# Attention keys turned as three parts and repeated through DRAM, maxima sent to the queries as rows by DMA

## The chip, the cores and the metric

One core of one Trainium2 chip runs the whole program: TensorE (PE, its weight loads PEld), VectorE (DVE), ScalarE (ACT), GpSimd (POOL) and SyncE (SP), which issues the DMAs. The metric is the device time of one execution in microseconds. Before the change it is 1216.41 us, the median of three runs (1214.39 to 1217.43).

## The reference

The kernel computes two layers on 8 batches of 512 tokens of width 128: attention and a slot mixture of experts, then a differential attention and a block with grouped attention and eight routed experts. Only the attention of the first layer is touched by the change. It has 16 heads of 8 channels, normalises keys and queries per head, and is causal:

```python
k = _layernorm((x @ Wk).reshape(b, t, h, s), kln_w, kln_b)
q = _layernorm((x @ Wq).reshape(b, t, h, s), qln_w, qln_b)
dot = jnp.einsum('bqhs,bkhs->bhqk', q, k) * scale
dot = jnp.where(causal, dot, -jnp.inf)
attn = jax.nn.softmax(dot, axis=-1)
out = jnp.einsum('bhqk,bkhs->bqhs', attn, v).reshape(b, t, e)
return out @ Wo + bo
```

## The kernel before

The stages follow one another: projection of q, k, v; slot experts; the first attention; then the second layer. The slot experts' last step, 32 sums of experts ("out" items), is mixed into the start of the attention stage. The attention stage works in 32 groups of four heads (8 batches, four groups each). Scores must be as exact as fp32 while the matmuls run in bf16, so q and k are each split into three bf16 parts, and the contraction has 64 rows per head (QL): six products of parts in rows 0 to 47, and two rows, at MAX_AT = 48, in which the negated maximum of the query's row, as two bf16 parts, meets ones in the key.

A group goes through these items. The letters are those of the code.

- nk, nq, nv, nb (once a batch, GpSimd, `normed` L777): normalising and splitting into parts in the padded tiles ks and qs, 64 columns a head; nv copies values, nb adds a bias. In the first round nb also clears kp (L817).
- K, Q (TensorE, `through_bank_6` L1917): eight transposes each of 128x128 bf16 into PSUM bank 6. ScalarE copies the bank to kt or qt1 (`turned` L1547). For K, SP then copies two halves of 64 rows from kt to kp by DMA (`spread_keys` L632, DMA at L643), so that the rows of the other head of a pair stay zero.
- q (eight units, `scores_q` L1875): scores with queries as rows, with the causal mask added by a matmul (L1886). A unit is one tile of 128 queries and one pair of heads, 128 to 512 keys wide. VectorE takes negated maxima of each unit (`max_q`, L1109) and after the eighth writes them as two bf16 columns into qs (`max_rows` L1112).
- Z: the queries are turned once more, with the maxima in them, into qt2 by eight transposes.
- k (eight units, `scores_k` L1890): scores with keys as rows, the maximum already subtracted. ScalarE takes the exponential (`expo`, L1562), GpSimd zeroes the diagonal blocks (m, L774).
- pv (four, `weigh_values` L1902): fp32 matmuls with the values into bank 7. ScalarE copies the sums to ot (`out_T`, L1568). O turns them back through bank 6 (L1951), VectorE divides by the sums (`normalise` L1120).
- A and W (every fourth group): the tokens are turned and multiplied with Wo (L1949), VectorE adds the residual (L1131 and after).

Bank 6 holds one of K, Q, Z, O, A, W at a time: each waits for the copy-out of the one before it. The q and k units share three pairs of PSUM banks in turn: each waits for the maximum or exponential of the third unit before it.

The order is written out by hand as due times in `OF_GROUP`, `OF_BATCH` and `OF_LAST_GROUP` (L158 to L162), in units of an eighth of a group. Every engine goes through the items that concern it in the order of these times. A round of the loop has two batches, 64 units. Items due before AHEAD = 16.5 are put 64 units later, into the round before, so a first round ahead of the loop holds just these, together with the 32 out items (`OUT_FROM`, `OUT_STEP`). Then come three loop rounds and a last one. The order within a round is a plain sort; a round ends with the items due latest, and the engines then jump.

SP goes through the same order in one queue. In the first round it also stages, after the last out item of a batch, the combination weights of the batch two further on (`stage_comb`, L626, 1 MB each).

## Time and profile before

The profiled execution took 1214.47 us, of which 1212.7 us are its span from the first to the last instruction; the clock granted to TensorE was 0.907 of full speed on average.

| engine | busy, us | share of the span | instructions |
|---|---|---|---|
| PE | 976.9 | 81% | 6564 |
| DVE | 723.9 | 60% | 1527 |
| ACT | 623.9 | 51% | 1158 |
| POOL | 573.4 | 47% | 641 |

The attention stage runs from about 245 to 656 us. In rows of the trace the first number is the start or the busy time, the engine's name stands before the line of the code, then come the operation, what it writes and reads, and its shape; brackets hold the idle time before it and what ended that. DMA issues stand on SPq. A matmul's duration holds its whole passage through the array, so what one costs is seen from the start of the next. PEclk 1.00 is 2.4 GHz, 0.50 is 1.2 GHz.

### The profile page before, as it was taken

To read this page: it belongs to the slowest core of one execution; us is meant where nothing else is said; L and a number is where in the kernel's file an instruction comes from. 1 tells how busy PE (TensorE), PEld (TensorE's weight loads), DVE (VectorE), ACT (ScalarE), POOL (GpSimd) and SP (SyncE) were. 2 spreads that over 40 slices of the span, in tenths; PEclk is the share of its full clock that TensorE was granted. 3 is DMA by queue.
4 is the path that set the end of the run, shared out by engine and by line. 5 is a ranking of instruction groups with operands and counts; after the bars stand their busy time and mean duration, and the time that the engine had idled before them with its cause. 6 is when DMAs were issued, how large, how long until landed. Compare 5 with 4: busy or idle time off the path is not lost.

```text
span 1212.7 us, 20812 instructions
## 1 busy us (share of the span) xinstructions
PE 976.9 (81%) x6564; PEld 633.8 (52%) x6564; DVE 723.9 (60%) x1527; ACT 623.9 (51%) x1158; POOL 573.4 (47%) x641
## 2 busy tenths in 40 slices
PE   7699989988998998999994855677966658887880
PEld 4355544486555555555552633444644337866770
DVE  6677781036776776777773699987544542432244
ACT  6555554414876876877873633347644442223310
POOL 3300009362665665666222377962255525566461
PEclk9899999999999999999997878789877878887885
DMA  4011111352101101101101950001010021122108
GB/s 129 14 57 69 69 70 52 121 177 67 28 20 28 27 19 28 26 20 27 28 10 44 155 143 0 1 1 35 17 39 31 19 74 53 59 73 78 32 16 221
DMA packets 67229, 66.01 MB, mean 54 GB/s; under 512 B 6562, under 2 KB 60268, under 8 KB 65104
## 3 DMA queue, kind: packets, MB, share of 16 engines
q1 hardware_dynamic: 56784, 55.64, 17.0%
q0 software_dynamic: 4608, 6.64, 1.7%
q10 hardware_dynamic: 5760, 2.70, 0.9%
q8 instruction: 48, 0.79, 0.3%
q14 instruction: 29, 0.24, 0.1%
HBM read 29.94 MB, written 29.51 MB: 49 GB/s over the span
## 4 chain that ended last, share of the span: by engine, by line
PE 42%; DVE 16%; issue 6%; another core or an unknown queue 4%; ACT 4%; POOL 2%; DMA 1%; ACTq 1%; SPq 0%; DVEq 0%; POOLq 0%
PE banks L2113 6%; PE banks L1912 6%; PE banks L2121 6%; PE banks L1884 5%; PE banks L1898 5%; PE banks L1938 3%; PE banks L2043 2%; PE banks L1886 2%; PE banks L2062 2%; DVE B_mneg L1109 2%; DVE D_ao L1262 2%; PE banks L1951 1%; DVE D_dmx L1215 1%; DVE D_pr L1225 1%
## 5 line engine op out<-in xcount | busy, mean ns | idle before, releaser
L1109 DVE TENSOR_REDUCE B_mneg<-banks 128x2 f32<-128x256 f32 (+3 forms) x256 | 208.5, 824 | 76.6 <-PE banks L1886 68.0
L1562 ACT ACTIVATE B_pt<-banks 128x1024 f32<-128x1024 f32 (+3 forms) x256 | 178.7, 708 | 72.2 <-PE banks L1898 67.9
L774 POOL TENSOR_SCALAR_AFFINE_SELECT B_pt<-B_pt 128x512 f32<-128x512 f32 x128 | 81.2, 635 | 170.2 <-ACT B_pt L1562 161.2
L1884 PE MATMUL banks<-B_kp,B_qt 128*128 128x384 bf16 (+3 forms) x512 | 126.0, 300 | 1.8 <-DVE B_mneg L1109 0.7
L954 POOL DMA_INDIRECT y_dram<-F_yo,F_ide x80 | 81.1, 1014 | 92.4 <-DVE F_yo L1417 71.0
L1898 PE MATMUL banks<-B_qt,B_kp 128*128 128x256 bf16 (+3 forms) x512 | 112.0, 301 | 10.0 <-issue 5.1
L1706 ACT ACTIVATE F_gh<-banks 128x512 f32<-128x512 f32 (+1 forms) x96 | 47.8, 527 | 119.5 <-PE banks L2113 76.4
L913 POOL DMA_INDIRECT rows_dram<-F_xs,F_rowi x64 | 64.5, 1008 | 87.8 <-DVE F_xs L1293 42.7
L1886 PE MATMUL banks<-B_mask_q,B_identb 128*128 128x128 bf16 x512 | 101.8, 219 | 0.0
L1912 PE MATMUL banks<-B_pt,B_vp 128*32 128x512 f32 (+3 forms) x1024 | 95.5, 445 | 1.4 <-ACT B_ot L1568 0.7
L2121 PEld LDWEIGHTS banks<-F_gw,F_gh 128*128 128x128 f32 x640 | 77.7, 199 | 1.4
L1417 DVE TENSOR_TENSOR F_yo<-banks,F_she 128x512 f32<-128x512 f32 (+1 forms) x24 | 14.5, 603 | 107.0 <-PE banks L2121 90.6
L1553 ACT COPY B_qt<-banks 128x1024 bf16<-128x1024 bf16 x64 | 64.6, 1009 | 26.6 <-PE banks L1938 25.7
L2121 PE MATMUL banks<-F_gw,F_gh 128*128 128x128 f32 x640 | 78.2, 281 | 0.0
L2043 PE MATMUL banks<-D_qk 128*128 128x512 f32 x128 | 75.3, 675 | 0.0
L1884 PEld LDWEIGHTS banks<-B_kp,B_qt 128*128 128x128 bf16 x512 | 49.8, 97 | 35.4 <-DVE B_mneg L1109 7.2
L1633 ACT ACTIVATE D_pr<-banks,D_dmx 128x512 f32<-128x512 f32 x64 | 44.2, 691 | 45.0 <-DVE D_dmx L1215 41.2
L899 POOL TENSOR_TENSOR D_prodv<-D_gex,D_q 128x64 f32<-128x64 f32 (+7 forms) x64 | 60.2, 984 | 14.2 <-ACT D_gex L1679 10.3
L1512 ACT ACTIVATE C_ec<-banks,C_nmax 128x512 f32<-128x512 f32 x68 | 47.0, 697 | 38.1 <-DVE C_nmax L1055 36.5
L1215 DVE TENSOR_REDUCE D_dmx<-banks 128x1 f32<-128x512 f32 x64 | 43.8, 685 | 37.9 <-remote 19.0
L2113 PE MATMUL banks<-F_xh,F_w1h 128*128 128x512 f32 (+1 forms) x96 | 44.4, 462 | 26.1 <-issue 21.7
L746 POOL CAST B_identb<-ident 128x128 bf16<-128x128 f32 x1 | 0.3, 290 | 137.2 <-ACT C_comb L1505 137.2
(269 smaller groups left out, 2270.5 us busy)
## 6 DMA issues: line engine op xcount, KB each, us to landing
comb_dram<-C_comb SPq DMA_DIRECT2D x8, 1024.0 KB, 3.8
C_cst<-comb_dram SPq DMA_DIRECT2D x8, 1024.0 KB, 4.8
B_kp<-B_kt SPq DMA_DIRECT2D x64, 128.0 KB, 2.4
rows_dram<-D_zeros SPq DMA_DIRECT2D x8, 650.0 KB, 16.5
F_xe<-rows_dram SPq DMA_DIRECT2D x8, 650.0 KB, 3.9
C_w<-w_in SPq DMA_DIRECT2D x16, 256.0 KB, 2.9
y_dram<-D_zeros SPq DMA_DIRECT2D x2, 2048.0 KB, 18.1
F_gw<-mw_in SPq DMA_DIRECT2D x16, 256.0 KB
```

The source lines that it names most:

```text
L774: g.affine_select(out=w, in_=w, compare_op=ALU.is_ge, fill=0.0, base=0, pattern=[[0, G], [1, P]], channel_multiplier=-1).then_inc(B_md, 1)
L954: pool.indirect_dma_start(out=y_dram[:, :], out_offset=bass.IndirectOffsetOnAxis(ap=ide[:, par, m:m + 1], axis=0), in_=yo[:, par, m, :], i ...
L1109: v.tensor_reduce(mneg[:, g % 2, qt, 2 * hp:2 * hp + 2], banks2[pair_of_banks(item)][:, :, 0:(qt + 1) * P], X, ALU.max, negate=True).then_ ...
L1553: a.copy(dst, bank[6][:] if kind == "A" else bank[6][:].bitcast(BF16)).then_inc(B_me, 1)
L1562: a.activation(pt[:, 2 * hp:2 * hp + 2, PT_AT[kt]:PT_AT[kt] + w], banks2[pair_of_banks(item)][:, :, 0:w], ACT.Exp).then_inc(B_ex, 1)
L1884: t_.matmul(dst, qt1[:, g % 2, hp, qt * P:(qt + 1) * P], kp[:, g % NG, hp, h, 0:(qt + 1) * P], start=True, stop=False)
L1886: ins = t_.matmul(banks2[ring][:, h, qt * P:(qt + 1) * P], identb[:], mask_q[:], start=False, stop=True)
L1898: ins = t_.matmul(dst, kp[:, g % NG, hp, h, kt * P:(kt + 1) * P], qt2[:, g % 2, hp, kt * P:T], start=True, stop=True)
L1912: ins = t_.matmul(bank[7][SL * r:SL * r + SL, kt * P:T], vp[:, g // NG, kt, SL * h:SL * h + SL], pt[:, r, PT_AT[kt]:PT_AT[kt] + T - kt * P ...
L2043: t_.matmul(bank[2 + (n - 1) % 3][:], qk[:, b % 2, h, t * P:(t + 1) * P], qk[:, b % 2, 2 + h, :], start=True, stop=True).then_inc(D_sf, 1)
L2113: ins = t_.matmul(bank[m][:, 0:n * P], w_[:, e, m * P:(m + 1) * P], x_[:, e, n0 * P:(n0 + n) * P], start=(i == 0), stop=(i == 2))
L2121: ins = t_.matmul(bank[4 + alt][:, t * D:(t + 1) * D], gh[:, alt, m, t * P:(t + 1) * P], gw2[:, e, m, :], start=(m == 0), stop=(m == NJ - 1))
```

## The change

Keys are kept as three parts of 8 channels a head (24 columns in place of 64), so that a group of four heads has 96 columns and turns in four transposes. SP writes the 96 rows to DRAM (item K), waits until they are there, and reads them back six times with repeats into the rows of kp where each part belongs (a new item R: six DMAs). The rows of ones in kp are written once by DMA at the start. The maxima go into a small tile mq of eight columns a tile, Z turns only that in four transposes, ScalarE copies eight rows, and SP sends them by four DMAs into the rows of qt where Q had left zeros. Thus qt has four slots and serves both q and k units; qt2 is gone. The clearing of ks on GpSimd goes. All due times are set anew. The core of the diff:

```diff
-PART_AT = ((slice(0, 3), slice(3, 6, 2), 4), (slice(2, 5), slice(1, 6, 4), 0))
+PART_AT = ((slice(0, 3), slice(3, 5), 5), (slice(0, 1), slice(1, 2), 2))
+PARTS = (6, 3)
+PART_RUNS = ((0, 3), (3, 2), (5, 1))
...
-OF_GROUP = {"q": (-0.6, 0.4, 2.0, 3.3, 3.7, 4.1, 5.1, 7.0), "k": (11.4, 12.4, 14.3, 15.3, 16.3, 17.6, 18.6, 19.0),
-            "m": (14.8, 17.1, 18.4, 20.4), "pv": (15.8, 18.7, 21.9, 22.3), "K": (-8.7,), "Q": (-4.0,), "Z": (9.9,), "O": (24.1,)}
-OF_BATCH = {"nk": (-34.0, -33.6, -32.8, -31.3, -26.6, -26.3, -23.3), "nq": (-23.1, -20.0, -19.0, -17.6, -16.5, -15.4, -13.6),
-            "nv": (-8.1,), "nb": (-13.5,)}
-OF_LAST_GROUP = {"A": 27.2, "W": 29.7}
+OF_GROUP = {"q": (-1.5, -0.2, 1.6, 3.0, 3.4, 4.2, 6.4, 6.9), "k": (14.9, 15.2, 16.8, 18.1, 18.8, 19.1, 19.5, 21.3),
+            "m": (16.0, 18.8, 22.4, 23.5), "pv": (18.3, 22.5, 23.5, 24.4), "K": (-11.5,), "R": (-7.6,), "Q": (-4.6,), "Z": (9.9,),
+            "O": (26.6,)}
+OF_BATCH = {"nk": (-37.9, -33.1, -31.8, -29.9, -28.4, -25.8, -24.5), "nq": (-24.3, -21.3, -14.4, -12.1, -10.9, -9.1, -7.2),
+            "nv": (-6.6,), "nb": (-7.0,)}
+OF_LAST_GROUP = {"A": 31.1, "W": 32.2}
...
-OUT_FROM, OUT_STEP = -8.6, 0.61
+OUT_FROM, OUT_STEP = -8.6, 0.7
...
             sp.wait_ge(B_kz, 1)
+            for r in range(2):
+                sp.dma_start(kp[QL * r + MAX_AT:QL * r + MAX_AT + 2, :, :, r, :].rearrange("p g a t -> p (g a) t"),
+                             onesb[0:2, :].unsqueeze(1).broadcast_to([2, NG * 2, T])).then_inc(B_ko, 16)
...
-                    for r in range(2):
-                        rows = slice(QL * r, QL * r + QL)
-                        sp.dma_start(kp[rows, g % NG, :, r, :], kt_[rows, g % 2]).then_inc(B_kp[g % NG], 16)
...
+                    elif kind == "K":
+                        sp.wait_ge(B_me, B_ROUNDS.passed("misc", it, ahead, "K", g, 0))
+                        sp.dma_start(keys_dram[slot].rearrange("a r p t -> (a r p) t"),
+                                     kt_[0:G * PARTS[1] * HD, g % 2, :]).then_inc(B_kw[slot], 16)
...
+                    elif kind == "R":
+                        sp.wait_ge(B_kw[slot], 16 * B_ROUNDS.passed(f"K{slot}", it, ahead, "K", g, 0))
+                        sp.sem_inc(turns, 1)
+                        sp.wait_ge(B_s2, B_ROUNDS.passed("k", it, ahead, "k", g - NG, 7))
+                        for r in range(2):
+                            for at_, parts in PART_RUNS:
+                                rows = slice(QL * r + at_ * HD, QL * r + (at_ + parts) * HD)
+                                sp.dma_start(kp[rows, slot, :, r, :], keys_dram[slot, :, r, 0:parts * HD, :].rearrange("a p t -> p a t")
+                                             ).then_inc(B_kp[slot], 16)
...
+                    elif kind == "Z":
+                        sp.wait_ge(B_me, B_ROUNDS.passed("misc", it, ahead, "Z", g, 0))
+                        for h in range(G):
+                            rows = slice(QL * (h % 2) + MAX_AT, QL * (h % 2) + MAX_AT + 2)
+                            sp.dma_start(qt[rows, slot, h // 2, :], mt[2 * h:2 * h + 2, g % 2, :]).then_inc(B_mr[g % 2], 16)
...
             g.memset(qs[:], 0.0)
-            own.link(g.memset(ks[:], 0.0))
+            g.memset(onesb[:], 1.0)
...
-                    rows = qs[:, g // NG, :, :].rearrange("p t (h s) -> p t h s", s=QL)[:, :, G * (g % NG):G * (g % NG) + G, :]
+                    rows = mq[:, g % 2].rearrange("p t (h a) -> p t h a", a=2)
...
-                        act.wait_ge(B_kp[(g - 2) % NG], 32 * B_ROUNDS.passed(f"K{(g - 2) % NG}", it, item in EARLY, "K", g - 2, 0))
-                    a.copy(dst, bank[6][:] if kind == "A" else bank[6][:].bitcast(BF16)).then_inc(B_me, 1)
+                        act.wait_ge(B_kp[(g - 2) % NG], 96 * B_ROUNDS.passed(f"K{(g - 2) % NG}", it, item in EARLY, "K", g - 2, 0))
+                    rows = slice(0, {"K": G * PARTS[1] * HD, "Z": 2 * G}.get(kind, P))
+                    src = bank[6][:] if kind == "A" else bank[6][rows, :].bitcast(BF16)[:, 0:2 * T if kind == "Q" else T]
+                    a.copy(dst, src).then_inc(B_me, 1)
...
-                        pe.wait_ge(B_me, B_ROUNDS.passed("misc", it, item in EARLY, "Z", g, 0))
+                        pe.wait_ge(B_mr[g % 2], 64 * B_ROUNDS.passed(f"Z{g % 2}", it, item in EARLY, "Z", g, 0))
...
+                            if kind == "K":
+                                k = G * PARTS[1] * HD
+                                ins = t_.transpose(halves[0:k, cols], ks[:, g // NG, t, (g % NG) * k:(g % NG + 1) * k], identb[:])
+                            elif kind == "Z":
+                                ins = t_.transpose(halves[0:2 * G, cols], mq[:, g % 2, t, :], identb[:])
...
             pe.wait_ge(B_const, 1)
+            pe.wait_ge(B_ko, 32)
             pe_round(-1, True)
```

## Rows read from the trace of the kernel before

**Rows 1.** Busy time by stretch: PE, PEld, DVE, ACT, POOL, PEclk, DMA share, GB/s.
```profile
300.00:600.00 300.00, 285.81 (x2914) 163.40 (x2910) 217.97 (x376) 231.86 (x324) 183.63 (x232) 1.00 0.10 24
```
**Rows 2.** Timeline of one group: start, duration, engine, line, operation, [idle before].
```profile
399.90 0.66 PE L1951 MATMUL banks<-ident,B_ot 128*128 128x128 f32 x4
400.39 0.38 PE L1898 MATMUL banks<-B_qt,B_kp 128*128 128x256 bf16 x2
...
401.38 0.62 PE L1938 MATMUL banks<-B_identb,B_qs 128*128 128x128 bf16 x8 [0.16 <-DVEq L1131]
401.84 0.27 PE L1884 MATMUL banks<-B_kp,B_qt 128*128 128x256 bf16 x1
...
404.48 0.61 PE L1938 MATMUL banks<-B_identb,B_qs 128*128 128x128 bf16 x8
405.24 1.01 ACT L1553 COPY B_qt<-banks 128x1024 bf16<-128x1024 bf16 x1
...
409.48 1.06 PE L1912 MATMUL banks<-B_pt,B_vp 128*32 128x512 f32 x8
410.48 0.66 PE L1951 MATMUL banks<-ident,B_ot 128*128 128x128 f32 x4
```
**Rows 3.** DMA issues on SP by line: ns min/median/max; time to landing; one small DMA.
```profile
L643 SPq DMA_DIRECT2D B_kp<-B_kt x64: 590/598/1137, 247.6 to 614.7; - x64
DMA to landing us min/median/max: 2.3/2.4/3.9
...
L626 SPq DMA_DIRECT2D C_cst<-comb_dram x8: 328/333/424, 227.9 to 277.4; - x8
...
D_lnc<-lnc_in SPq DMA_DIRECT2D x1, 2.0 KB, 1.7
```
**Rows 4.** Groups by line, 320 to 600 us: busy, mean ns, idle before and releaser.
```profile
L1568 ACT COPY B_ot<-banks 128x512 f32<-128x512 f32 x24 | 13.9, 581 | 0.0
L774 POOL TENSOR_SCALAR_AFFINE_SELECT B_pt<-B_pt 128x512 f32<-128x512 f32 x98 | 62.2, 635 | 99.9 <-ACT B_pt L1562 91.2 <-PE banks L1912 3.0 <-POOL B_qs L802 2.9
```
**Rows 5.** Timeline of the stage's start, on POOL, PE and SP.
```profile
239.02 6.92 POOL L817 MEMSET B_kp<- 128x8192 bf16 x1 [19.37 <-PE banks L1822]
...
245.43 1.01 PE L1938 MATMUL banks<-B_identb,B_ks 128*128 128x128 bf16 x8 [1.06 <-ACT C_eo L1537]
246.59 8.42 PE L1855 MATMUL banks<-C_eo,C_cst 128*128 128x128 f32 x64
...
256.36 4.73 PE L1855 MATMUL banks<-C_eo,C_cst 128*128 128x128 f32 x40 [0.90 <-DMA C_cst<-comb_dram]
...
251.47 0.34 SPq L626 DMA_DIRECT2D C_cst<-comb_dram  x1
```
**Rows 6.** Timeline of PE over the first turn of the loop.
```profile
384.12 0.66 PE L1951 MATMUL banks<-ident,B_ot 128*128 128x128 f32 x4
...
385.51 0.66 PE L1951 MATMUL banks<-ident,B_atok 128*128 128x128 f32 x4 [0.29 <-DVEq L1131]
386.84 1.16 PE L1949 MATMUL banks<-wo,B_aT 128*128 128x128 f32 x8 [0.68 <-ACT B_aT L1553]
390.59 0.39 PE L1898 MATMUL banks<-B_qt,B_kp 128*128 128x256 bf16 x2 [2.59 <-issue]
```
**Rows 7.** Timeline of the stage's end: last q unit, its first k unit, last residual.
```profile
634.05 0.39 PE L1884 MATMUL banks<-B_kp,B_qt 128*128 128x512 bf16 x1
...
639.63 0.61 PE L1898 MATMUL banks<-B_qt,B_kp 128*128 128x512 bf16 x2 [0.28 <-ACT B_pt L1562]
...
655.51 0.69 DVE L1137 TENSOR_TENSOR x<-banks,x 128x512 f32<-128x512 f32 x1 [4.01 <-PE banks L1949]
```
**Rows 8.** Busy time by stretch at the start and the loop turn, columns as in rows 1.
```profile
246.00:247.00 1.00, 0.85 (x7) 0.61 (x5) 0.00 (x0) 0.52 (x1) 0.00 (x0) 0.50 0.00 0
...
248.00:249.00 1.00, 1.00 (x7) 1.00 (x7) 0.33 (x1) 0.00 (x0) 0.00 (x0) 0.62 0.03 8
...
388.00:390.00 2.00, 0.00 (x0) 0.00 (x0) 1.57 (x5) 0.00 (x0) 0.00 (x0) 1.00 0.00 0
```

More of the change, by code:

```diff
@@ L181 @@
     "m": lambda x: x[0] == "m", "pv": lambda x: x[0] == "pv", "ot": lambda x: x[0] == "pv" and x[2] == NT - 1,
+    "Z0": lambda x: x[0] == "Z" and x[1] % 2 == 0, "Z1": lambda x: x[0] == "Z" and x[1] % 2 == 1,
     "rows": lambda x: x[0] == "q" and x[2] == 7, "misc": lambda x: x[0] in "KQZOAW",
@@ L477, in build @@
         B_kp = [sem(f"B_kp{i}") for i in range(NG)]
+        B_kw = [sem(f"B_k_written{i}") for i in range(NG)]
+        B_mr, B_ko = [sem("B_max_rows_even"), sem("B_max_rows_odd")], sem("B_kp_ones")
         B_s1, B_mx, B_m = sem("B_scores_q"), sem("B_max"), sem("B_max_in_q")
@@ L628, in _ @@
                 stage_comb(b)
-            key_skips = [Skip(B_ROUNDS, sp, B_kp[g], f"K{g}", 32) for g in range(NG)]
+            key_skips = [Skip(B_ROUNDS, sp, B_kp[g], f"K{g}", 96) for g in range(NG)]
+            write_skips = [Skip(B_ROUNDS, sp, B_kw[g], f"K{g}", 16) for g in range(NG)]
+            max_skips = [Skip(B_ROUNDS, sp, B_mr[i], f"Z{i}", 64) for i in range(2)]
             sp.wait_ge(B_kz, 1)
+            for r in range(2):
+                sp.dma_start(kp[QL * r + MAX_AT:QL * r + MAX_AT + 2, :, :, r, :].rearrange("p g a t -> p (g a) t"),
+                             onesb[0:2, :].unsqueeze(1).broadcast_to([2, NG * 2, T])).then_inc(B_ko, 16)
@@ L650, in _ @@
             for g in range(NG):
[L651 removed]
+                sp.wait_ge(B_kp[g], 96 * (2 * (B // 2 + 2) - 1))
             sp.sem_inc(B_end, 1)
@@ L802, in normed @@
                             own.link(g.tensor_copy(parts[:, :, at_], flat.unsqueeze(2).broadcast_to(
-                                [P, NT * H, len(range(6)[at_]), HD])))
+                                [P, NT * H, at_.stop - at_.start, HD])))
                         elif step == 4:
-                            own.link(g.tensor_tensor(flat, flat, parts[:, :, 2], ALU.subtract))
+                            own.link(g.tensor_tensor(flat, flat, parts[:, :, PART_AT[n][0].start], ALU.subtract))
                         else:
-                            g.tensor_tensor(parts[:, :, PART_AT[n][2]], flat, parts[:, :, 5], ALU.subtract).then_inc(ready, 1)
+                            g.tensor_tensor(parts[:, :, PART_AT[n][2]], flat, parts[:, :, PART_AT[n][1].start],
+                                            ALU.subtract).then_inc(ready, 1)
                             pool.wait_ge(ready, it * 2 + (2 * ahead + b + 1))
@@ L1114, in max_rows @@
                     dve.wait_ge(B_mx, B_ROUNDS.passed("q", it, item in EARLY, "q", g, i))
[L1115 to L1118 removed]
+                    rows = mq[:, g % 2].rearrange("p t (h a) -> p t h a", a=2)
+                    own.link(v.tensor_copy(rows[:, :, :, 0], mneg[:, g % 2, :, :]))
+                    v.tensor_tensor(rows[:, :, :, 1], mneg[:, g % 2, :, :], rows[:, :, :, 0], ALU.subtract).then_inc(B_m, 1)
                 def normalise(g):
@@ L1583, in act_round @@
                     elif kind in ("K", "Q", "Z", "A"):
-                        turned(item, {"K": kt_[:, g % 2].rearrange("p a t -> p (a t)"), "Q": qt1[:, g % 2].rearrange("p a t -> p (a t)"),
-                                      "Z": qt2[:, g % 2].rearrange("p a t -> p (a t)"), "A": aT[:]}[kind])
+                        turned(item, {"K": kt_[0:G * PARTS[1] * HD, g % 2, :], "Q": qt[:, g % NG].rearrange("p a t -> p (a t)"),
+                                      "Z": mt[0:2 * G, g % 2, :], "A": aT[:]}[kind])
                         if first:
@@ L1932, in through_bank_6 @@
                             pe.wait_ge(B_ks if kind == "K" else B_qs, batches(item))
-                        src, halves = ks if kind == "K" else qs, bank[6][:].bitcast(BF16)
-                        for hp in range(2):
-                            c0 = ((g % NG) * 2 + hp) * P
-                            for t in range(NT):
-                                k = (hp * NT + t) * P
-                                ins = t_.transpose(halves[:, k:k + P], src[:, g // NG, t, c0:c0 + P], identb[:])
+                        halves = bank[6][:].bitcast(BF16)
+                        for t in range(NT):
+                            cols = slice(t * P, (t + 1) * P)
+                            if kind == "K":
[3 more added lines that the diff above has]
+                                ins = t_.transpose(halves[0:2 * G, cols], mq[:, g % 2, t, :], identb[:])
+                            else:
+                                for hp in range(2):
+                                    c0 = ((g % NG) * 2 + hp) * P
+                                    ins = t_.transpose(halves[:, hp * T + t * P:hp * T + (t + 1) * P],
+                                                       qs[:, g // NG, t, c0:c0 + P], identb[:])
                         ins.then_inc(B_mf, 1)
```

50 lines of the change are left out of this document (24 added, 26 removed).

## The prediction

> **What bounds the kernel now.** Read the busy shares by stretch first, then one group of the attention stage in order of time, then the places where that order is broken: its start, its loop turns, its end. In the 300 us that hold most of the stage TensorE is busy 95% at full clock, ScalarE 77%, VectorE 73%, GpSimd 61%, DMA 10% [rows 1]. A group goes by in 10.58 us, from one O turn to the next (399.90 to 410.48), with short waits only: the turn of the maxima (Z, 401.38) comes 0.16 late behind bank 6, which O left 1.48 us before [rows 2]. So TensorE's issue sets the pace, and bank 6, through which K, Q, Z and O all go, is next in line. The reader is to see that this is no free gain: whatever takes work off TensorE is worth it only if the new order keeps TensorE fed.
>
> **The change, part by part.** The sum is made against the profiled execution, 1214.47 us (1212.7 of them span), 1.94 below the median 1216.41.
>
> *Turns.* K goes from eight transposes to four, Z from eight to four. Eight take 0.46 us (401.38 to 401.84 [rows 2]), so 0.057 a pass of 128 columns, and the change takes 0.46 us off each of 32 groups: at most 14.7 us in all, if nothing else is late.
>
> *What is late next in a group.* I count the new order of items by time within a period: k2, q2, Z, k3, pv0, O, k4, q3, k5, Q, q4, k6, q5, K, k7, q6, pv1, q0, k0, q7, k1, pv2, q1, pv3. The four users of bank 6 now stand close together. O holds the bank 1.48 us from its start [rows 2]; TensorE reaches Q after O's own 0.49 (399.90 to 400.39) and k4, q3, k5, which are 4+6+4 passes, 0.80 together: Q waits about 0.2. Q's copy starts 0.76 after its transposes (404.48 to 405.24) and takes 1.01, so K may start some 1.85 after Q; between them stand Q's 0.46 and q4, k6, q5 (8+2+8 passes, 1.03): K waits about 0.4. Per group -0.46, -0.16 for the old wait at Z, +0.6: nothing left. In the eight groups with A and W, VectorE's residual makes TensorE wait in other places anyway, and I let 0.2 stand for each, -2 us in all. Bounds: no new wait, -0.46 in 28 groups, -13; waits for the three pairs of score banks on top, +0.3 each (twice what Z waits now), +8. I take -2: the spacing in bank 6 is read from rows directly, the bank pairs are not.
>
> *DMA chain of the maxima.* Behind Z come a copy, four DMA issues of SP and their landing, before k0 may start. An issue takes 0.33 to 0.60; landings are 1.7 for 2 KB and 2.4 for 128 KB [rows 3]. From Z's start: 0.22 and 0.3 to the copy's start, up to 0.8 behind an exponential, 0.58 for a copy of 512 columns (B_ot's length [rows 4]), three issues 1.0 to 1.8, landing 1.7 to 2.4: 3.8 to 6.1 us. From Z to k0 TensorE has Z itself (0.23), pv0 and pv1 of up to 1.0 each (409.48 [rows 2]) and the items between, about 6.8 with the waits above. Hidden, with 0.7 to 3 to spare; if not, the k units and behind them the pv of the group stand still. On SP, Z stands behind R's wait for the write of K and R's six issues (2.0 to 3.6); K's write lands some 3.7 us after K is turned, its repeats end near the time Z's copy ends, and 0.3 of delay fits the margin. R's other wait, for k7 of four groups before, is over by then, and so is that of ScalarE's K copy for the repeats of two groups before; behind that copy stand the exponentials.
>
> *Costed at nothing.* ScalarE's copies fall from 1.01 to about 0.58 twice a group; ScalarE was waiting for TensorE. GpSimd's key splits are shorter, and the 6.92 us clearing of ks goes; GpSimd waits 91 us in the stretch for exponentials [rows 4] and before the clearing of kp for a matmul, so neither ends a path. If its cover went, the mask ahead of pv0 would gain at most one such step.
>
> *Start of the stage.* TensorE now waits, ahead of its first item, for the ones that DMA writes into kp, and these wait for kp's clearing. That ends at 239.02 + 6.92 = 245.94 [rows 5]; a second issue and a landing later it is 248.1 to 249.0, where K0 started at 245.43 and the first expert sum at 246.59. Behind TensorE's wait stand all 32 expert sums. Then SP: R0 waits for K0's write and issues six DMAs before it stages batch 2. K0's copy ends near 250, its write lands near 252.5, the issues end at 254.5 to 256.1; batch 2 was staged at 251.47 and its sums began 256.36 [rows 5]. The same 4.9 later gives 259.4 to 261.0: +3.0 to +4.6. Four K turns of 0.23 less come back. I take +3, bounds +1 (if later idle swallows some) and +5.
>
> *Loop turns.* Items due before 16.5 belong to the next round. In the old order O, k4, q1, A, W end a round; from O (384.12) over A (385.51) and W (386.84) to the first matmul after the jump (390.59) it is 6.47 us, with k4 and q1 inside [rows 6]. In the new order pv3 of group 7 falls at 80.4 and O, A, W at 82.6, 87.1, 88.2, all behind the last early item: O now waits in the open for the copy of its input (0.3 and 0.58), and k4 and q1 (8 passes, 0.46) no longer fill a wait. +1.3 at each of three turns: +4, bounds +2 and +5.
>
> *End of the stage.* Between q7 of the last group (634.05) and its k0 (639.63) [rows 7] a copy shrinks by 0.43, Z by 0.23, and four issues and a landing come in: +2.1 to +3.6. About 1.5 us of k1, k2 and two pv now stand behind q7, not before it, so that q7 comes earlier by that: +0.6 to +2.1. I take +1.
>
> Sum: -2 + 3 + 4 + 1 = +6, 1220.5 against the profiled execution, 1222 at the level of the median.
>
> A rule that speaks against the change: at the first expert sums, after TensorE had waited, the granted clock is 0.50, the lower level of 1.2 GHz, until about 249 [rows 8]. The Trainium skill (TensorE: Matmul & The Clock Gate, section "HAM oscillation — how this bites in real kernels") says that waits repeated at each turn of a loop make the array start cold each time. At the old loop turn the clock stayed at 1.00 through 2.59 us of idle, so the trace does not bear it out there; the longer turn might.
>
> **The rivals.** (1) TensorE keeps the whole saving: the new order was free of waits at Q and K, because other items slip in between. Then -13 to -14.7; with the lower bounds of the three serial places, 1 + 2 + 0.6, that is 1205 to 1207 at the median's level, with the values taken above 1210 to 1211; I write 1208. For it: TensorE is the bound. Against: a transpose through bank 6 cannot start before the last one is copied out, and O, Q and K stand within 1.9 units of eight. (2) The gain in the groups covers the serial costs: half of 0.46 in 28 groups, -6.5, against +8: 1218; no change to be told. (3) The maxima come late: each group's k0 waits for DMA. It decides from the point where copy to landing passes the margin of 0.7; with 0.60 an issue and the 3.9 us landing seen once [rows 3], the chain is 7.6 against 6.8; 0.5 a group in 30 groups is 15 us on top of the sum: 1237. Against: the median landing is 2.4. (4) The clock falls at the three turns: 3 us at half speed each, 1.5 lost, +4.5: 1226. The rule above is beside this one; the chance is small as the old turn kept its clock.
>
> **How the numbers follow.** Forecast 0.43 (own range 1217 to 1226), rival 1 0.19, rival 2 0.22, rival 3 0.08, rival 4 0.08. What a measurement can tell from no change is about 0.3%, 3.6 us: 1212.8 to 1220. Faster is rival 1 and a little of 2: 0.20. Slower is the forecast without its lowest part, rivals 3 and 4: 0.53. The rest, 0.27, is no change. The range must reach into rivals 1 and 4 and leaves out most of rival 3 and the low half of rival 1: 1206 to 1234.
>
> **What would show it.** In the trace after: TensorE's first item of the stage near 248.5 and batch 2's sums near 260; a PE idle ahead of O at three loop turns, and 1.3 us more from the last pv to the first matmul of the next round; O to O still between 10.3 and 10.7 us, with waits of Q on VectorE's drain and of K on ScalarE's copy; k0 never waiting for B_qt by DMA; the last residual some 3 to 9 us after 655.51. A period near 10.1 makes rival 1 right, k0 waiting on DMA rival 3, a clock of 0.50 behind the turns rival 4. A start that isn't later, or turns that aren't longer, would make the forecast wrong at those steps.

## The result, and the profile after

The changed kernel takes 1235.58 us (median of 10 runs), the kernel before 1215.59 beside it: ratio 1.0148, 95% interval 1.0109 to 1.0187. Slower was forecast, but at +6 us; it is +20, and the time lies just above the range that was given, 1206 to 1234.

The two profiled executions (1214.47 and 1236.83 us) are compared from the clearing of the keys' buffer kp, where the attention stage begins, to the last residual: 239.02 to 655.51 before [rows 5, 7], 241.81 to 673.41 after, so 416.5 against 431.6 us, +15.1. The other 7.3 us between the two profiles stand outside the stage: 2.8 ahead of it, 4.5 behind it. They are not of the change as far as the runs show. The stretch ahead took 239.0 us in the kernel before and 238.4 in experiment 4, with the change, at a mean granted clock of 0.98; it took 241.8 in the changed kernel and 241.9 in experiment 11's second version, without the change, at 0.96. The stretch behind the last residual took 551.5 to 565.1 us in the profiles of the study, 552.4 in a version with the change and 552.3 in one without (experiments 10 and 11). So the stage is what is explained below, and stage times are the sharper measure of an edit.

The +15.1, taken apart at the O turns (one a group, 32 in all; a step from O to O is counted from start to start) and at the rows where a group's maxima are ready:

| part of the stage | forecast | measured | from |
|---|---|---|---|
| start, to the third group's maxima | +3 | +4.5 | 72.6 against 68.1 us from the clearing of kp |
| groups within three rounds of the loop | -2 | -2.9 | six steps from O to O: 66.11, 65.89, 65.87 before, 64.98, 64.97, 64.98 after |
| three loop turns | +4 | +14.4 | two steps from O to O: 26.27, 26.19, 25.29 before, 31.97, 33.15, 27.06 after |
| last round and end | +1 | -0.9 | what is left |
| sum | +6 | +15.1 | |

To the maxima of the fourth or fifth group the start is +3.6 or +3.7, and nothing is left for the last line: these two lines are known to about 1 us. The lines of the rounds and turns don't depend on that choice.

TensorE is busy 92.6% in the 300 us where it was 95.3% [rows 1], and the clock, 1.00 before, is 0.97. Busy time by stretch, of the changed kernel, columns as in [rows 1]. The lines behind the first are the first turn of the loop and the third:

```profile
300.00:600.00 300.00, 277.72 (x2568) 143.43 (x2566) 195.44 (x361) 195.87 (x307) 172.92 (x218) 0.97 0.10 27
...
394.00:396.00 2.00, 1.54 (x8) 1.24 (x6) 0.22 (x1) 0.00 (x0) 0.00 (x0) 0.50 0.03 8
396.00:398.00 2.00, 0.72 (x3) 0.28 (x3) 1.71 (x9) 0.00 (x0) 0.00 (x0) 0.50 0.04 8
...
400.00:402.00 2.00, 1.50 (x9) 0.67 (x9) 0.69 (x1) 0.34 (x1) 0.00 (x0) 0.50 0.00 0
...
588.00:590.00 2.00, 1.41 (x6) 1.41 (x7) 0.00 (x0) 0.54 (x1) 0.00 (x0) 0.54 0.03 8
590.00:592.00 2.00, 2.00 (x14) 1.31 (x12) 0.95 (x3) 0.66 (x1) 0.00 (x0) 0.60 0.00 0
```

Behind all three turns the granted clock falls to the lower level, 1.2 GHz (0.50 from 496 to 502 us at the second); at the three old turns it stayed at 1.00 ([rows 8] show the first). What TensorE does there, in order of time (the first turn; then the second turn's rows that answer to it, with the O ahead of it and the O behind it):

```profile
390.80 0.66 PE L1989 MATMUL banks<-ident,B_ot 128*128 128x128 f32 x4 [0.71 <-ACT B_ot L1598]
392.19 0.66 PE L1989 MATMUL banks<-ident,B_atok 128*128 128x128 f32 x4 [0.73 <-DVEq L1159]
393.52 2.02 PE L1987 MATMUL banks<-wo,B_aT 128*128 128x128 f32 x8 [0.68 <-ACT B_aT L1583]
397.28 0.82 PE L1929 MATMUL banks<-B_qt,B_kp 128*128 128x384 bf16 x2 [1.74 <-issue]
400.50 0.29 PE L1917 MATMUL banks<-B_mask_q,B_identb 128*128 128x128 bf16 x1 [2.19 <-issue]
413.96 0.66 PE L1989 MATMUL banks<-ident,B_ot 128*128 128x128 f32 x4
...
478.93 0.66 PE L1989 MATMUL banks<-ident,B_ot 128*128 128x128 f32 x4
487.74 0.66 PE L1989 MATMUL banks<-ident,B_ot 128*128 128x128 f32 x4 [0.71 <-ACT B_ot L1598]
...
494.54 0.50 PE L1929 MATMUL banks<-B_qt,B_kp 128*128 128x384 bf16 x2 [2.92 <-issue]
497.88 0.29 PE L1917 MATMUL banks<-B_mask_q,B_identb 128*128 128x128 bf16 x1 [2.73 <-issue]
512.08 0.66 PE L1989 MATMUL banks<-ident,B_ot 128*128 128x128 f32 x4
```

Against [rows 6]: O waits 0.71 for its copy and A 0.73 (none and 0.29 before), at the first turn W runs at half speed (2.02 for 1.16), and the one gap of 2.59 that ended with issue has become two, 1.74 and 2.19, then 2.92 and 2.73. The last O of a round comes 8.81 us behind the one ahead of it, not 10.5: nothing of the next round is left to stand between them. From O to O over the turn it is 23.16 and 24.34 us where it was 15.78.

Within a round the new order costs what it saves. One group, timeline of TensorE:

```profile
360.75 0.66 PE L1989 MATMUL banks<-ident,B_ot 128*128 128x128 f32 x4
...
362.31 0.62 PE L1975 MATMUL banks<-B_identb,B_qs 128*128 128x128 bf16 x8
...
364.03 0.42 PE L1969 MATMUL banks<-B_identb,B_ks 128*96 128x128 bf16 x4
364.41 0.28 PE L1929 MATMUL banks<-B_qt,B_kp 128*128 128x128 bf16 x2
...
369.71 0.39 PE L1971 MATMUL banks<-B_identb,B_max_q 128*8 128x128 bf16 x4
370.02 0.50 PE L1929 MATMUL banks<-B_qt,B_kp 128*128 128x384 bf16 x2
...
371.45 0.66 PE L1989 MATMUL banks<-ident,B_ot 128*128 128x128 f32 x4
```

The waits of weight loads, 320 to 600 us (what waits, for what: total, times, longest):

```profile
PEld banks L1969 <- ACT B_qt L1583: 7.6, 19, 0.4
PEld banks L1975 <- DVEq L1159: 4.9, 20, 0.3
```

Q (L1975) and K (L1969) now wait for bank 6, 0.25 and 0.4 us each time; the usual step from O to O is 10.54 where [rows 2] show 10.58. No score of keys waits for the maxima's DMA.

What TensorE itself saves and loses is seen from start to start (medians of the groups from 320 to 600 us). To the start of the next item K takes 0.39 and Z 0.32, where their eight transposes took 0.45 and 0.46: 0.20 a group is saved, not 0.46. Ahead of Z 0.09 is lost, where it was 0.32; ahead of Q 0.13 and ahead of K 0.28, where nothing was. In experiment 5, where K waits for nothing, its four transposes take 0.22; the four of Z, eight columns each, take 0.32 there too. Why these four don't take half of eight was not tried.

The start, on PE and SP, answering [rows 5]:

```profile
252.02 0.63 PE L1969 MATMUL banks<-B_identb,B_ks 128*96 128x128 bf16 x4 [4.86 <-DMA B_kp<-B_onesb]
252.81 7.63 PE L1885 MATMUL banks<-C_eo,C_cst 128*128 128x128 f32 x48
...
263.53 2.94 PE L1885 MATMUL banks<-C_eo,C_cst 128*128 128x128 f32 x24 [0.58 <-DMA C_cst<-comb_dram]
...
256.25 2.17 SPq L666 DMA_DIRECT2D B_kp<-keys_dram  x6
258.68 4.43 SPq L636 DMA_DIRECT2D C_cst<-comb_dram  x2
```

The line of L666 is R, that of L636 the staging of batches 2 and 3. From the clearing of kp the first K turn is 10.2 us away (6.4 before), the sums of batch 2 are 21.7 (17.3 before), behind R's six issues.

### The profile page after: what moved, and what is told of

Same layout as the page of the kernel before. It is cut to its first block, busy times and chain, and to the rows that moved or that the text cites. A ratio compares the mean times of both kernels' runs of the same rounds, so it can differ in the third digit from the quotient of the medians.

```text
span 1235.1 us, 20693 instructions
## 1 busy us (share of the span) xinstructions
PE 982.3 (80%) x6308; PEld 617.5 (50%) x6308; DVE 704.3 (57%) x1527; ACT 592.3 (48%) x1158; POOL 554.0 (45%) x632
## 4 chain that ended last, share of the span: by engine, by line
PE 41%; DVE 12%; ACT 7%; issue 7%; another core or an unknown queue 5%; POOL 2%; DMA 1%; ACTq 1%; SPq 1%; DVEq 0%; POOLq 0%
PE banks L1943 7%; PE banks L2152 6%; PE banks L2160 5%; PE banks L1929 5%; PE banks L1915 4%; ACT B_qt L1583 2%; PE banks L1989 2%; PE banks L2082 2%; DVE D_ao L1290 2%; DVE D_dmx L1243 2%; PE banks L1917 1%; ACT B_pt L1592 1%; DVE D_gun L1285 1%; PE banks L2101 1%
## 5 line engine op out<-in xcount | busy, mean ns | idle before, releaser
L1138 DVE TENSOR_REDUCE B_mneg<-banks 128x2 f32<-128x256 f32 (+3 forms) x256 | 205.4, 822 | 62.4 <-PE banks L1917 53.8
L1592 ACT ACTIVATE B_pt<-banks 128x1024 f32<-128x1024 f32 (+3 forms) x256 | 174.3, 703 | 91.3 <-PE banks L1929 90.9
L1915 PE MATMUL banks<-B_kp,B_qt 128*128 128x128 bf16 (+3 forms) x512 | 127.3, 302 | 2.7 <-DVE B_mneg L1138 1.2
L2101 PE MATMUL banks<-D_vt,D_dfT 128*128 128x128 f32 x256 | 40.8, 310 | 24.9 <-ACT D_dfT L1671 15.1
## 6 DMA issues: line engine op xcount, KB each, us to landing
rows_dram<-D_zeros SPq DMA_DIRECT2D x8, 650.0 KB, 16.5
```

The costliest lines, as they stand in the source:

```text
L1138: v.tensor_reduce(mneg[:, g % 2, qt, 2 * hp:2 * hp + 2], banks2[pair_of_banks(item)][:, :, 0:(qt + 1) * P], X, ALU.max, negate=True).then_ ...
L1592: a.activation(pt[:, 2 * hp:2 * hp + 2, PT_AT[kt]:PT_AT[kt] + w], banks2[pair_of_banks(item)][:, :, 0:w], ACT.Exp).then_inc(B_ex, 1)
L1915: t_.matmul(dst, qt[:, g % NG, hp, i0:i0 + P], kp[:, g % NG, hp, h, 0:i0 + P], start=True, stop=False)
```

## Experiments

Ratios are against the kernel before, run beside each. Stage times are from the profiles, clearing of kp to last residual; the changed kernel's is 431.6. The diffs are shortened to what the edit is about; where a border or a loop moves, the counts that the engines wait for are adapted to it, and with the wider overlap kp is still cleared once, ahead of the first batch. The recorded expectations give the border between rounds in us; its unit is that of the due times, an eighth of a group. What they call the wait for the output buffer is the wait of experiment 2.

**1. A wider overlap of the rounds.** Items due before 24.5 (not 16.5) are done in the round before, so that the next round's q and k stand between the last O, A and W.

```diff
-AHEAD = 16.5
+AHEAD = 24.5
```

> The changed kernel with the border between rounds at 24.5 instead of 16.5, so that O, A and W of group 7 fall among items of the next round and a round no longer ends in a drained chain. Theory: the three loop turns cost the changed kernel 5.7, 7.0 and 1.8 us more than before, because O, A and W stand alone at the round's end, the granted clock falls to 0.50 there and a second issue gap of 2.2 to 2.7 us follows; with the chain covered by other items the clock stays at 1.00, the turns lose 8 to 14 us together, and the time falls from about 1235 to 1221 to 1227. Rival: the turn's price is the fetch of instructions behind the jump (two issue gaps, about 4 to 5.5 us) whatever stands there; then the gaps stay and the time falls by 3 us at most.

1214.03 us, ratio 1.0002 (0.9968 to 1.0035); stage 411.5. That is 20 us, all of it at the turns: two steps from O to O over a turn take 24.6, 24.7 and 22.5 us (31.97, 33.15, 27.06 in the changed kernel), the rest of the rounds is unchanged. It fell below what was expected (8 to 14 us at the turns): the overlap took back more than the 14.4 that the turns had cost more than before, as the second gap went, the clock stayed at 1.00, and the kernel before too pays for its emptied list (experiment 11). First turn, TensorE:

```profile
398.47 0.61 PE L1989 MATMUL banks<-ident,B_atok 128*128 128x128 f32 x4
...
400.24 1.11 PE L1987 MATMUL banks<-wo,B_aT 128*128 128x128 f32 x8
...
403.79 0.50 PE L1929 MATMUL banks<-B_qt,B_kp 128*128 128x384 bf16 x2 [2.08 <-issue]
```

A and W wait for nothing now; one gap at the jump is left. So the turns carry the loss, not the groups; the start's loss is still in the 411.5.

**2. The wait for the ones in kp moved** from ahead of the whole round to the first scores that read them.

```diff
-            pe.wait_ge(B_ko, 32)
             pe_round(-1, True)
...
                     if i == 0:
+                        if first and g == 0:
+                            pe.wait_ge(B_ko, 32)
                         pe.wait_ge(B_me, ...)
```

> The changed kernel with TensorE's wait for the ones in kp moved from ahead of its first item to its first score matmul. Theory: the 4.86 us that TensorE stands idle ahead of the first K turn go, the expert sums start some 3.4 us earlier, and as batch 2 of the weights is still staged behind R0's six issues, 2 to 3.5 us of it reach the end: 1231.5 to 1233. Rival: the staging of the weights by DMA sets the pace of the expert sums, the earlier start turns into a longer wait at batch 2, and the time falls by less than 1 us.

1226.22 us, ratio 1.0124 (1.0069 to 1.0179). The stage took 431.4 us, so nothing of this edit is seen in it: its first O came 1.5 us earlier (the wait ahead of batch 2 grew from 0.58 to 2.65, as the rival had it), and the turns with a jump took 0.9 and 0.4 more. Both gaps stay at both jumps. What the run took less lies behind the stage (552.4 us there, 561.7 in the changed kernel's profile) and is not its doing as far as it can be told.

**3. Bank 6 spread, first try.** Q and K later.

```diff
-"K": (-11.5,), "R": (-7.6,), "Q": (-4.6,)
+"K": (-10.0,), "R": (-7.6,), "Q": (-3.4,)
```

> The changed kernel with Q due at -3.4 instead of -4.6 and K at -10.0 instead of -11.5, so that the four users of bank 6 no longer stand within 2.6 units. Theory of the prediction: in a group Q waits 0.2 and K 0.4 us for bank 6; both waits go, the period falls from 10.55 to 10.0 to 10.2 us, 28 groups give 10 to 14 us, the time is 1221 to 1226. Rival: something else sets the period (the pairs of score banks, drained by VectorE and ScalarE), and the period stays at 10.4 or more: 1231 to 1236.

1266.99 us, ratio 1.0454 (1.0400 to 1.0508): a miss. The step from O to O became 11.7 us. In that order only k7 stands between Q and K, and K waits for Q's copy out of the bank:

```profile
347.23 0.42 PE L1969 MATMUL banks<-B_identb,B_ks 128*96 128x128 bf16 x4 [0.93 <-ACT B_qt L1583]
```

It shows that a turn waits for the last one's copy, but gives no price for a free bank.

**4. TensorE's later instructions moved in the program.** 48 idle semaphore increments ahead of the first round, run once.

```diff
+            for _ in range(48):
+                pe.sem_inc(turns, 1)
             pe.wait_ge(B_ko, 32)
             pe_round(-1, True)
```

> The changed kernel with 48 semaphore increments more on TensorE ahead of the stage, in its idle wait for the ones; every later instruction of TensorE moves by 48 places in the program and nothing else changes. Theory: the second issue gap behind the jump comes from where the loop's first instructions lie in the program; with other places it goes or moves, the gap of 2.2 to 2.7 us is missing at both jumps, and the time falls by 4 to 6 us to 1229 to 1231. Rival: the second gap comes from the drained turn itself or from the lower clock; it stays, and the time is within 1 us of the changed kernel.

1224.65 us, ratio 1.0118 (1.0068 to 1.0168); stage 429.0, although its start, to the third group's maxima, is 3.5 us longer by the increments. (The rest of what the run took less lies behind the stage: 551.5 us.) At both jumps only the first gap is left; the first jump, TensorE:

```profile
397.82 0.66 PE L1929 MATMUL banks<-B_qt,B_kp 128*128 128x384 bf16 x2 [3.00 <-issue]
```

Two steps over these turns take 29.62 and 29.34 us, 2.35 and 3.81 less. Nothing in the loop was altered, and its steps from O to O within a round are the same, so the second gap depends on where the loop's instructions lie; one other place was tried.

**5. Bank 6 spread, second try.** Q behind q4, K behind q0. (The expectation says behind k0; by its due time and in the trace K comes ahead of k0.)

```diff
-"K": (-11.5,), "R": (-7.6,), "Q": (-4.6,)
+"K": (-9.45,), "R": (-7.6,), "Q": (-4.58,)
```

> The changed kernel with the due times of Q and K moved so that neither stands close behind the other's copy out of bank 6: Q just behind q4 (due -4.58 in place of -4.6), K just behind k0 (due -9.45 in place of -11.5); nothing else. Theory 'bank 6 sets the period within the stage': Q's wait (about 0.3 us a group) and K's wait (up to 0.4 us a group) go, a group of eight batches takes about 10.1 us in place of 10.55, and with 29 groups in the steady stretch the time falls by 10 to 13 us below the changed kernel's. Rival 'TensorE's own work sets it' : the waits move to other rows (K's copy is now late for what reads the keys, or O waits longer), the period stays at 10.4 or above, and the time moves by less than 4 us. If the keys reach the first residual scores too late by the shorter distance, the period rises above 10.6 and the time lies above the changed kernel's.

1256.34 us, ratio 1.0273 (1.0220 to 1.0326); stage 450.7, step from O to O 11.24. The waits for bank 6 are gone from TensorE, and scores wait for ScalarE's exponentials instead (326 to 377 us, less than five groups: total, times, longest):

```profile
PE banks L1917 <- ACT B_pt L1592: 2.9, 4, 0.7
...
PEld banks L1915 <- ACT B_pt L1592: 6.2, 12, 0.7
```

The theory that bank 6 alone sets the period falls: with it free, in this order, the three pairs of score banks are next, and dearer. Of what was expected only the last case came, a longer step, and by another cause than late keys.

**6, 7, 8. Both edits at the turn; the kernel before with the wider overlap; the changed kernel again.** Experiment 6 is 1 and 2 together; 7 puts a wider overlap into the kernel before:

```diff
-AHEAD = 16.5
+AHEAD = 22.0
```

> The changed kernel with both edits at the loop turn together: the lists of the next iteration are begun 24.5 us ahead in place of 16.5 (as in the first run of this study), and the wait for the output buffer stands at the first scores of the loop and not ahead of its first round. Theory 'the turns carry the loss, and the wider overlap already covers nearly all of it': 1 to 3 us below the run with the wider overlap alone (ratio 0.997 to 1.000 against the kernel before). Theory 'each edit removes a part of its own': the 2.9 us of the second edit comes on top, ratio about 0.998. Rival 'the moved wait only moves the gap': ratio 1.000 to 1.003, and the two gaps that end with issue stay at the jumps.

> The kernel before, with the wider overlap alone (22.0 us in place of 16.5; nothing of the change). Theory 'a turn costs what stands uncovered behind the last item, in either kernel': in the kernel before the three last items O, A and W of a round stand alone at a turn, some 5 us from one to the next more than within a round, so each of three turns gives back 2 to 3 us and the time falls by 5 to 9 us, to about 1206. Rival 'only the changed kernel's longer lists run out at the turns, the kernel before has its turns covered': within 2 us of the kernel before. If the wider overlap is what the changed kernel needs merely to be level, the first theory says that it does not beat the kernel before once both have it.

> The changed kernel itself once more, beside the three runs above on the same chip, so that each edit is read against it directly: ratio 1.011 to 1.019 against the kernel before, that is 1226 to 1236 us. Its runs lay in two groups (1225 to 1229 and 1235 to 1242); the theory that the clock behind the loop turns makes the two groups expects, in a profile near 1226, a granted clock of 0.9 or more in the 10 us behind a jump where the profile at 1237 shows 0.50; the rival expects the clock at 0.50 there in both, and the difference elsewhere.

The changed kernel again: 1238.13 us, ratio 1.0137 (1.0080 to 1.0195), stage 431.8. All its runs lay at 1236 or above, so a profile of the lower of its two groups of times was not had. That of experiment 2, at 1227.7, comes near: its stage is as long (431.4) with the clock at 0.50 behind both jumps, and it is shorter behind the stage. So, as far as this one tells, the clock at the turns does not make the two groups. Both edits: 1212.85, 0.9899 (0.9865 to 0.9934), stage 410.7, 0.8 below experiment 1, and one gap stays at each jump (2.16 and 2.05); its ratio lies lower by more than its stage explains, on a chip where the kernel before took 1223. The kernel before with the overlap: 1217.91, 0.9967 (0.9932 to 1.0002), stage 414.8, 1.7 less than before; its third turn, which has no jump (the loop ends), fell from O to O 14.80 to 12.05 (0.7 of it is lost again in the next step, 11.15 for 10.44), the two with a jump stayed at 16.02 and 15.93. Less than the theory's 5 to 9: in the kernel before the jump and the emptied list stand at the same place, and taking one away leaves the other. What is left is not the gap alone (2.43 and 2.44): the clock falls behind both jumps, where the kernel before kept it. It also falls at the second turn of experiment 6, which takes 15.23 where the first takes 14.15. Busy time by stretch, two lines of experiment 7 and one of experiment 6:

```profile
396.00:398.00 2.00, 2.00 (x19) 1.16 (x12) 0.42 (x1) 1.18 (x2) 0.00 (x0) 0.50 0.00 0
...
488.00:490.00 2.00, 2.00 (x16) 0.96 (x16) 0.02 (x1) 1.29 (x2) 0.00 (x0) 0.50 0.00 0
```

```profile
492.00:494.00 2.00, 2.00 (x12) 0.32 (x10) 0.66 (x1) 1.61 (x3) 1.34 (x3) 0.50 0.03 8
```

**9. No jump.** TensorE's rounds written out.

```diff
-            with pe.Fori(0, B // 2 - 1) as it:
+            for it in range(B // 2 - 1):
                 pe_round(it, False)
```

> The changed kernel with TensorE's rounds written out one behind the other in place of a loop (the three rounds of the loop as three copies of its body with constant wait counts; the loops of the other engines stay). No computation is left out. Theory 'two of the three turns lose to the jump itself': the two gaps that end with issue at each of the first two turns (1.74 and 2.19 us, 2.92 and 2.73 us in the changed kernel) go, O to O over a turn falls from 23.2 and 24.3 us to the 18.3 us of the third turn, which has no jump, and the time falls by 10 to 11 us, to a ratio of 1.005 to 1.008. Rival 'the gaps are covered or come back': the gaps go, but the loops of ScalarE, VectorE or GpSimd jump as well and end the wait, O to O stays above 21 us, and the time falls by less than 5 us. On the clock behind the turns: if the idle time of the gaps lowers it, the granted clock stays at 1.00 behind the first two turns; if the emptied last items O, A and W lower it, it shows 0.50 to 0.60 as behind the third turn of the changed kernel.

1220.59 us, ratio 1.0071 (1.0030 to 1.0112); stage 421.7, 10 less. O to O over the turns: 17.74, 18.86, 17.30 us (23.16, 24.34, 18.25 with the loop). First turn, TensorE:

```profile
392.54 0.66 PE L1989 MATMUL banks<-ident,B_atok 128*128 128x128 f32 x4 [0.73 <-DVEq L1159]
393.87 1.16 PE L1987 MATMUL banks<-wo,B_aT 128*128 128x128 f32 x8 [0.68 <-ACT B_aT L1583]
394.86 0.49 PE L1929 MATMUL banks<-B_qt,B_kp 128*128 128x384 bf16 x2
```

Busy time by stretch at the first turn and, from 484 on, at the second:

```profile
394.00:396.00 2.00, 1.68 (x14) 1.30 (x14) 0.69 (x1) 0.53 (x1) 0.00 (x0) 1.00 0.00 0
...
484.00:486.00 2.00, 1.18 (x5) 0.78 (x6) 0.03 (x1) 0.58 (x1) 0.00 (x0) 0.59 0.00 0
486.00:488.00 2.00, 2.00 (x10) 1.77 (x11) 0.00 (x0) 0.00 (x0) 0.00 (x0) 0.50 0.00 0
488.00:490.00 2.00, 2.00 (x12) 0.97 (x10) 1.60 (x6) 1.11 (x2) 0.00 (x0) 0.50 0.00 0
```

Both gaps are gone: the jump makes them. The emptied items O, A and W alone can lower the clock: it fell at the second turn and not at the first or third, with the same work. That turn is 1.1 us longer than the first, which prices a fall of the clock net of what it hides: behind the first turn TensorE waits 0.39 and 1.01 us for VectorE, behind the second not at all.

**10, 11. Everything at the turns, with and without the change.** Experiments 6 and 9 together; and 7 and 9 in the kernel before.

> The changed kernel with three edits at the turns: lists begun 24.5 us ahead, the wait for the output buffer at the loop's first scores, TensorE's rounds written out without a jump. Theory 'what is left at a turn is the jump': with the first two of these edits a turn with a jump still showed O to O 14.15 and 15.23 us against 11.93 at the turn without one, so 2 to 3 us at each of two turns go, about 5 us in all: ratio 0.984 to 0.988 against the kernel before, and O to O at every turn 12.0. Rival 'the other engines' jumps take its place': ratio 0.988 to 0.993, O to O stays above 13.5 at the first two turns.

> The kernel before with its turns made as cheap: lists begun 22.0 us ahead, TensorE's rounds written out without a jump; nothing of the change. It asks what the change is worth once neither kernel loses at its turns. Theory 'the jump, not the emptied items, was what the kernel before lost at its first two turns' (with the wider overlap alone O to O stayed at 16.02 and 15.93 there and fell from 14.80 to 12.05 at the third): O to O falls to about 12.1 at all three, 7 to 8 us less, ratio 0.989 to 0.993. Theory 'the change pays within the stage': the kernel above with the change lies 2 to 5 us below this one (its groups of eight take 0.9 to 1.1 us less a round, its last round 1.7 us less, its start costs 4). Rival 'the change pays nothing': the two are level within 2 us.

With the change 1202.97 us, ratio 0.9930 (0.9905 to 0.9955), stage 406.5; without it 1201.00, 0.9899 (0.9872 to 0.9926), stage 407.4. O to O over a turn is 11.93 three times in the first, 12.05 three times in the second; the step behind it is up to 0.7 longer than in the changed kernel in the first, up to 1.0 longer than before in the second. The first's ratio missed what was expected (0.984 to 0.988), which was reckoned from experiment 6's. That the jump, with the clock's fall behind it, was what was left at the first two turns of experiment 7 holds: they fall from 16.02 and 15.93, and the stage is 9.1 us shorter than before. So both versions beat the kernel before, and the change is worth about nothing once neither loses at its turns: 0.9 us of stage in its favour, 2 us of median against it. The theory that it pays 2 to 5 us is not borne out.

**12. SyncE's order at the start,** in the version of experiment 10: the six issues R of groups 0 and 1 behind the loads of C_cst.

```diff
-                yield 8 * g + time, (kind, g, i)
+                yield 8 * g + time + (1.6 if kind == "R" and g < 2 else 0), (kind, g, i)
```

> The last version (three edits at the turns) with one more: on SyncE's queue the six issues that spread a group's keys stand behind the loads of C_cst in the first two groups, not ahead of them (due times of R of groups 0 and 1 later by 1.6); nothing else. Theory 'the start's loss is the six issues ahead of the load': TensorE's waits of 2.77 and 1.73 us for C_cst fall to those of the kernel before with the same edits (0.75 and 0.51), the stage (from the memset of the keys' buffer to the reciprocal behind the last residual) falls from 412.2 us to 409 to 410, and the ratio lies at 0.990 to 0.992 where the last version had 0.993. Rival 'another wait stands behind it' (the copies of keys and queries, the maxima of group 0): the stage stays within 1 us of 412.2. If the keys of group 0 then come too late for its first scores, these show a wait for DMA and the stage is longer than 412.2.

1205.89 us, ratio 0.9930 (0.9899 to 0.9961); stage 406.2 (406.5 without the edit, which is the expectation's 412.2, counted to a later row), so nothing is gained. The waits for C_cst fell as expected, and the first O came 4.7 us earlier. Start of the stage on TensorE, in the version of experiment 10 and then in this one:

```profile
258.57 4.57 PE L1885 MATMUL banks<-C_eo,C_cst 128*128 128x128 f32 x24 [2.77 <-DMA C_cst<-comb_dram]
...
271.23 1.16 PE L1885 MATMUL banks<-C_eo,C_cst 128*128 128x128 f32 x8 [1.73 <-DMA C_cst<-comb_dram]
```

```profile
257.44 2.94 PE L1885 MATMUL banks<-C_eo,C_cst 128*128 128x128 f32 x24 [0.82 <-DMA C_cst<-comb_dram]
...
267.47 1.16 PE L1885 MATMUL banks<-C_eo,C_cst 128*128 128x128 f32 x8 [0.72 <-DMA C_cst<-comb_dram]
```

The waits of the same version, 320 to 600 us:

```profile
PE banks L1917 <- DMA B_kp<-keys_dram: 1.2, 3, 0.7
```

It was given back: due times hold in every round, so two groups of each round spread their keys later, three times first scores wait for kp (this line is absent in the version without the edit), and two steps of each round, 10.54 to 10.80 us, became 11.04 to 11.50. The start's price is shown; a version that moves R in the first round alone was not run.

## Why the prediction was right in direction and short in size

- **Groups (-2): right in sum, not by its terms.** -2.9. The usual step of 10.54 us lies in the 10.3 to 10.7 foreseen, and Q and K wait for bank 6 as the count of the new order had it (0.25 and 0.4 on the weight loads). But on TensorE the shorter turns save 0.20 and not 0.46, the wait at Z gave back 0.23 and not 0.16, and Q and K lose 0.41 and not 0.6: -0.02 where -0.02 was reckoned, so the agreement is in part luck. Rival 1 (the whole saving is kept) wanted a step near 10.1 and falls.
- **DMA chain of the maxima (nothing): right.** No score waits for it. The time came near rival 3's 1237 for another reason than rival 3's.
- **Start (+3, bounds +1 and +5): right, somewhat small.** +3.6 to +4.5. The sums of batch 2 came 4.4 us later, as the 3.0 to 4.6 said; I had taken some of it off.
- **End (+1): a little high.** -0.9 to 0, by what is left over.
- **Loop turns (+1.3 at each of three, bounds +2 and +5 in all): the step that failed.** It measured +5.7, +7.0 and +1.8. The mechanism named was there: the lists run empty, and O, A and W stand in the open. Its own price was even a little high: at the third turn without a loop and with the clock at 1.00 (experiment 9) two steps take 26.20 us against 25.29 before, +0.9. What the step left as it was, is what grew. First, the gap behind the jump: I took 2.59 us [rows 6] for granted in both kernels. In the kernel before it cost little: over 22.5 us for a turn with neither jump nor emptied list (experiment 11), the emptied list alone takes 2.8 more (its third turn, 25.29), the jump alone 4.0 (experiment 7, a fall of the clock included), both together only 3.7, with the clock at 1.00 (with the next step counted in, 2.0, 2.9 and 2.7). What overlaps is in the rows behind the third turn of the kernel before, two waits for VectorE that are not there behind its two jumps:

```profile
573.27 0.62 PE L1938 MATMUL banks<-B_identb,B_qs 128*128 128x128 bf16 x8 [0.83 <-DVEq L1138]
...
575.98 0.28 PE L1884 MATMUL banks<-B_kp,B_qt 128*128 128x256 bf16 x1 [0.65 <-DVE B_mneg L1109]
```

So 2.8 less 1.48, and a gap of 2.5 to 2.6, make 3.8 to 3.9; the count is good to about half a us. The same count for the changed kernel in experiment 4, which has no second gap: the emptied list takes 3.7 (26.20 against 22.47 in experiment 10), less the 0.96 of waits for VectorE behind it that the gap hides; the gaps take 3.00 and 2.61; that is 5.8 and 5.4 of the 7.2 and 6.9 measured, and the rest, 1.4 to 1.5, is left to the clock, which is at 0.50 behind both. Second, a second gap, 2.35 and 3.81 us (experiment 4 against the changed kernel). Third, the clock: 0.9 at the third turn (27.06 against 26.20), 1.1 between two turns of experiment 9 and of experiment 6, and the 1.4 to 1.5 above where it hides no wait. The step put the second gap and the clock at nothing.
- **Rival 4 (the clock falls at the three turns, 1.5 lost at each, chance 0.08): it happened,** at 0.9 to 1.5 each. I had argued from the old turn, which kept its clock through 2.59 us of idle [rows 8]; but the new turn is longer and has more idle time ahead of the jump. That is not the whole of it: in experiment 7 the clock fell behind gaps of 2.43 and 2.44 us with O, A and W covered, and in experiment 9 at one of three equal turns. The rule of the Trainium skill that stood there (TensorE: Matmul & The Clock Gate, section "HAM oscillation — how this bites in real kernels") is borne out by the 0.50 behind all three turns here, and not by the first and third turn of experiment 9, which kept 1.00.

That the jump makes the gaps is shown by experiment 9, and that the second one hangs on the place of the instructions by experiment 4. What the engine does in them no row shows. The Trainium skill (Runtime: NRT & Kernel Launch, section "Instruction fetch mechanics") says that instructions are fetched ahead in order, in blocks of 256, and that a taken branch whose target is outside the blocks at hand makes the engine wait for a fetch; by that, a loop head that lies shortly ahead of a block's end would wait twice. The gaps of 1.74 to 2.92 us, and the second one's going when 48 instructions were put ahead, agree with that; no run measured the fetch itself.

Open: why the changed kernel's times fall in two groups (1225 to 1229 and 1235 to 1242); at which turns the clock falls; what moves the time behind the stage by up to 13.6 us from one profile to another.

## What to carry to other kernels

Price a loop turn as a place of its own: what stands uncovered ahead of the jump, the gap behind it, the waits behind the turn that the gap may hide, and the clock after it are taken one by one; that the gap cost little in one order says nothing of another. A change that reorders items by due time must have the overlap of its rounds set anew; here that alone was worth 20 us of the stage, and writing the loop out for TensorE on top of it took both kernels below the old time. Moving one item's due time moves it in every round; what is meant for the start alone has to be moved in the first round alone. Four transposes in place of eight are not half the time until the trace says so: here they saved 0.20 us a group of 0.46.

## What the runs showed that was not expected

- At a jump TensorE stood still once or twice for 1.7 to 3.0 us, depending on where the loop's first instructions lie; written out, not at all.
- The cast of the maxima and the subtraction behind it took 558 and 360 ns on VectorE before, when they wrote into the tile that GpSimd also works on, and 183 and 180 ns into a tile of their own. There the maxima of two heads also stand two columns apart, where they stood 64 apart; which of the two is the cause was not tried. Groups by line, 320 to 600 us, the kernel before and then the changed one:

```profile
L1116 DVE CAST B_qs<-B_mneg 128x16 bf16<-128x16 f32 x24 | 13.4, 558 | 0.8
L1117 DVE TENSOR_TENSOR B_qs<-B_mneg,B_qs 128x16 bf16<-128x16 f32 x24 | 8.6, 360 | 0.8
```

```profile
L1145 DVE CAST B_max_q<-B_mneg 128x16 bf16<-128x16 f32 x23 | 4.2, 183 | 0.8
L1146 DVE TENSOR_TENSOR B_max_q<-B_mneg,B_max_q 128x16 bf16<-128x16 f32 x23 | 4.1, 180 | 0.8
```
